# One threefold broadcast load of the key stack in place of three loads

**Profile.** One profiled execution on the slowest core, in us unless ns is written; L12 is line 12 of the kernel. 1 busy time (PEld: TensorE's weight loads), 2 busy tenths in 40 slices (PEclk: granted clock), 3 DMA queues, 4 the chain that ended last, 5 costly groups with the idle time before them and its releaser, 6 DMA issues. The chain is left out here.

```text
span 2534.5 us, 37035 instructions
## 1 busy us (share of the span) xinstructions
PE 2114.8 (83%) x13706; PEld 1248.4 (49%) x13716; DVE 1609.2 (63%) x3495; ACT 1422.4 (56%) x2088; POOL 780.9 (31%) x426
## 2 busy tenths in 40 slices
PE   4999999999999826668727786999979747999798
PEld 2666666666666522612313543444446633444367
DVE  5888788787877456631356654777623586877324
ACT  3777777777777552379661343466654152666551
POOL 3777787776867301142102203100000022000000
PEclk8999999999999957889958897799999876999999
DMA  2000000000000050062050211211010003110100
GB/s 74 1 5 1 3 5 1 1 6 1 1 3 1 1 170 1 23 153 51 3 168 1 72 45 46 73 40 40 10 34 1 1 8 89 50 39 21 35 1 18
DMA packets 43910, 82.11 MB, mean 32 GB/s; under 512 B 8963, under 2 KB 17811, under 8 KB 40723
## 3 DMA queue, kind: packets, MB, share of 16 engines
q1 hardware_dynamic: 43730, 79.74, 11.4%
HBM read 64.09 MB, written 14.88 MB: 31 GB/s over the span
## 5 line engine op out<-in xcount | busy, mean ns | idle before, releaser
L800 ACT ACTIVATE probs<-psum_banks 128x1024 f32<-128x1024 f32 (+3 forms) x544 | 442.6, 864 | 298.9 <-PE psum_banks L670 233.2
L1231 POOL TENSOR_SCALAR l0a_rows<-l0a_rows,l0a_rinv 128x1024 f32<-128x1024 f32 x160 | 454.4, 2845 | 188.3 <-DVE l0a_rinv L1193 184.5
L879 DVE TENSOR_REDUCE neg_max<-psum_banks 128x1 f32<-128x512 f32 (+3 forms) x672 | 406.1, 659 | 163.8 <-PE psum_banks L702 100.4
L1181 DVE TENSOR_REDUCE l0a_nmax<-psum_banks 128x1 f32<-128x1024 f32 x256 | 312.5, 1221 | 139.9 <-PE psum_banks L1075 138.0
L666 PE MATMUL psum_banks<-q_stack,k_stack 75*128 75x512 bf16 (+7 forms) x1216 | 284.0, 338 | 53.5 <-ACT probs L800 26.4
L1127 ACT ACTIVATE l0a_rows<-psum_banks,l0a_nmax 128x1024 f32<-128x1024 f32 x256 | 285.8, 1116 | 60.8 <-DVE l0a_nmax L1181 59.4
L698 PE MATMUL psum_banks<-k_stack,q_stack 72*128 72x128 bf16 (+3 forms) x1024 | 250.4, 326 | 47.7 <-DMA q_stack<-q_parts 42.1
L1089 PE MATMUL psum_banks<-packed,l0a_rows 128*128 128x128 f32 x2048 | 267.2, 274 | 2.0 <-POOL l0a_rows L1231 0.9
L1074 PE MATMUL psum_banks<-l0a_kh,l0a_qw 128*128 128x512 f32 x512 | 242.9, 474 | 21.5 <-POOL l0a_qw L1220 13.7
L1089 PEld LDWEIGHTS psum_banks<-packed,l0a_rows 128*128 128x128 f32 x2048 | 239.2, 141 | 42.3 <-issue 4.8
L686 PE MATMUL psum_banks<-probs,v_ones 128*32 128x512 f32 (+3 forms) x2432 | 240.3, 506 | 10.0 <-ACT o_sum L771 6.5
(11 more groups left out here) (285 smaller groups left out, 3475.3 us busy)
## 6 DMA issues: line engine op xcount, KB each, us to landing
q_stack<-q_parts SPq DMA_DIRECT2D x24, 576.0 KB
k_stack<-k_parts SPq DMA_DIRECT2D x48, 192.0 KB
qkv<-in_l0f_w SPq DMA_DIRECT2D x6, 1024.0 KB, 5.4
moe_b<-in_l0f_b SPq DMA_DIRECT2D x32, 128.0 KB, 3.7
k_stack<-k_eight SPq DMA_DIRECT2D x16, 256.0 KB
l1f_w<-in_l1f_w SPq DMA_DIRECT2D x16, 256.0 KB, 4.6
q_stack<-q_parts SPq DMA_DIRECT2D x32, 96.0 KB
q_parts<-parts SPq DMA_DIRECT2D x12, 256.0 KB
```

Of the source, the lines that this page charges most:

```text
L800: act.activation(S.Pt[:, U % PBUFS, 2 * half:2 * half + 2, c0:HALF], PS[:, bank:bank + 2, c0:HALF], ACT.Exp).then_inc(exp_done, 1)
L879: dve.tensor_reduce(out, scores, AX, ALU.max, negate=True).then_inc(job_read, 1)
L1181: dve.tensor_reduce(R.nmax4[:, s % 4:s % 4 + 1], scores(s), AX, ALU.max, negate=True).then_inc(max_done, 1)
L1231: rows_divided.mark(pool.tensor_scalar(R.Pr[:, s % RING, :], R.Pr[:, s % RING, :], R.rinv4[:, s % 4:s % 4 + 1], None, ALU.mult))
```

**Starting point.**

- median of 3 runs: 2538.54 us (2536.24 to 2539.44)
- the profiled execution: 2536.24 us, span 2534.5 us
- TensorE, matmuls: 2114.8 us busy (83%)
- VectorE: 1609.2 us busy (63%)
- ScalarE: 1422.4 us busy (56%)
- GpSimd: 780.9 us busy (31%)
- DMA: 43910 packets, 82.11 MB, mean 32 GB/s

**Computes.**

```python
q = q.reshape(b, t, H, hd).transpose(0, 2, 1, 3)        # H = 16, hd = 8; k and v alike
att = jnp.einsum('bhqd,bhkd->bhqk', q, k) / jnp.sqrt(jnp.asarray(hd, x.dtype))
att = jnp.where(causal, att, jnp.asarray(-jnp.inf, att.dtype))
att = jax.nn.softmax(att, axis=-1)
y = jnp.einsum('bhqk,bhkd->bhqd', att, v)
y = y.transpose(0, 2, 1, 3).reshape(b, t, c)
```

**Modification.** One load with a source of four dimensions `[3, 24, 4, keys]`, the first with a step of zero, writes the 72 partitions of K that three loads of 24 partitions wrote. The number of increments that TensorE awaits for each group falls from 64 to 32 with it.

```diff
-    rows_of_stack, per_group, per_batch = (75, 64, 96) if use_max else (64, 128, 176)
+    rows_of_stack, per_group, per_batch = (75, 32, 96) if use_max else (64, 128, 176)
...
                 if use_max:
                     k_rows = short_keys(S, b, keys)[:, :, h0:h0 + 4, :].rearrange("d j h t -> (d j) h t")
                     q_rows = S.q_parts[b, :, :, h0:h0 + 4, :].rearrange("j d h t -> (j d) h t")
-                    for copy in range(3):
-                        sp.dma_start(S.Kst[24 * copy:24 * (copy + 1), at, :], k_rows).then_inc(loaded[g % SLOTS], 16)
+                    sp.dma_start(S.Kst[0:72, at, :], k_rows.unsqueeze(0).to_broadcast([3, 24, 4, keys])).then_inc(loaded[g % SLOTS], 16)
                     sp.dma_start(S.Qst[0:72, at, :], q_rows.unsqueeze(1).to_broadcast([24, 3, 4, T])).then_inc(loaded[g % SLOTS], 16)
```

**Predicted.** The matrix, vector and scalar engines were taken to set the pace, except at three first-load waits. Sooner issues (0.8 us) and a more even transfer (1 us) gave about 2 us off 2538.5: 2536.5 us, range 2532 to 2541.

**After the run.** Change in run time: +0.63%.

The kernel with the merged load took 2552.85 us (2546.31 to 2554.87, 6 runs) against 2536.98 us before it (6 runs): a ratio of 1.0063, 95% interval 1.0052 to 1.0076, about 16 us slower. The profiled execution has a span of 2553.4 us, 18.9 more than before.

What follows compares the result with a forecast made beforehand.

Steps and rivals of the forecast that it cites:

- The transfer could be spread more evenly.: First loads of stages: DMA share falls from 0.79 to 0.66 in last 3 us; 0.79 throughout would save 0.5 us.
- the 1 us: Total gain claimed from spreading the first load's transfer evenly: 0.5 us less, in two stages.
- The rival: Zero-step-outermost source puts K on few DMA engines: 8 to 10 us more in two starts, 2557 us; chance 0.10.
- Two issues fewer give 0.3 us at each start, 0.8 us in all: First loads of the three row-maxima stages: Q is issued 0.3 us sooner, three starts give 0.8 us.
- 21 of the 24 merged loads are off the path.: Three row-maxima stages: TensorE waits only for each stage's first load, 42.1 us over three times; other loads give nothing.
- The pace of the engines stays.: Rest of the row-maxima stages: matrix, vector and scalar engines set the pace, which the change leaves as it is.

**Why the prediction was wrong.**

**The outcome.** No change worth measuring was forecast (2536.5 us), and the kernel became 0.63% slower (2552.85 against 2536.98 us). The main cause: the new source has the three copies outermost, and a load is spread over DMA engines by its outermost step. All 72 rows of K then went through 3 of 16 engines, where three loads of 24 rows had used 12 (both numbers are worked out, from the DMA share and from the packet counts below). In the two stages with 1024 keys TensorE waits for the first load, and it started 4.4 and 4.8 us later after the first issue. The second group's load, in time before, came 1.5 and 1.2 us late. That is 11.9 us, less the 0.6 us by which the small load of the stage with windows let TensorE start sooner: its waits for these loads grew from 42.1 to 53.4 us. Three things show the cause: one merged load with 24 outermost, which writes the same bytes with the rows of K in another order, took 2536.16 us (ratio 0.999); the three loads kept, but each with 3 outermost, took 2559.07 us (1.0083); and the DMA share at the end of the changed load was 0.18, or three of sixteen.

**"The transfer could be spread more evenly."** This step failed, and its sign was wrong. It read a fall of the DMA share from 0.79 to 0.66 before the change as an uneven spread that one load could mend, worth 0.5 us in each of two stages, and gave no reason why the new source would be spread evenly. In its place the two starts came 4.4 and 4.8 us later. The outermost step of the source decides. Even the good form gave none of the 1 us: with 24 outermost the merged load started TensorE 9.86 us after the first issue, just as the three loads did.

Of the Trainium skill, the page "DMA: Bandwidth & Descriptors" states in its section "Why a DMA increments its semaphore by 16 and not by 1" that a load runs on the largest number of engines up to 16 that divides the outermost sizes of both its patterns. By that rule it is 12 for 24 rows, 6 for 6, and 3 for the changed one. The packets agree. The kernels with one load of 24, 6 or 3 outermost, with three loads of 3 outermost, and with the changed load from the third group on have 576, 720, 792, 648 and 594 packets fewer than the kernel before, exactly as it must be if each load adds one small packet for each engine so counted.

**The rival, with a chance of 0.10.** It was that the zero step outermost puts K on few engines, 2557 us in all. That was the mechanism, and it was given too little weight, though nothing in the rows spoke against it. Its size was off: 8 to 10 us at each start, against 4.4 and 4.8. Its own figures, 15 us for K on three engines where the whole load landed in 10, give 5 us, and it doesn't say where the rest comes from. It took 13 GB/s for each engine from a stretch where some twelve shared 165 GB/s; three alone moved 72 to 74 GB/s, 24 each. The 24 rows of 8 KB on one engine are 197 KB, 8 us at that rate. The rival also left out the second load of a stage and the clock below, and so came out near the total by errors that offset each other.

**"Two issues fewer give 0.3 us at each start, 0.8 us in all."** The issue was shorter as told: Q was issued 0.82 us after K began, not 1.19. How much of it reached the start depended on the load's size. In the stage with windows TensorE started 0.6 us sooner after the first issue (6.72 us, 7.36 before), and 0.5 us sooner with 24 outermost: more there than the 0.3 us forecast. In the two stages with 1024 keys, even with the load well spread, it started after 9.86 and 10.55 us against 9.86 and 10.49: nothing. So the sum of 0.8 us was not far off, but in the wrong places.

**"21 of the 24 merged loads are off the path."** Nearly: 19 are. The second group's load in the stages with 1024 keys had a slack of about 3 us. This is an estimate: 4.4 and 4.8 us of delay, if it is as late as the first, less the 1.5 and 1.2 that were waited for. With the merged load from the third group on only, the kernel took 2537.82 us (ratio 1.0001).

**"The pace of the engines stays."** This missed some 4 to 5 us. The median rose by 15.9 us, and the waits by 11.3. In the MoE that ends the kernel (a mixture-of-experts block; its router chooses the experts), whose instructions are the same, the first 32 matmuls, the 32 of the router and 16 more took 4.7 us longer after the change (second fence) than before it (first):

```profile
2407.57 15.47 PE L1721 MATMUL psum_banks<-x_norm_t,l1f_w 128*128 128x512 f32 x32 [1.52 <-PEq L69]
2422.88 3.63 PE L1741 MATMUL psum_banks<-packed,x_norm_t 128*128 128x8 f32 x32
2426.37 7.11 PE L1721 MATMUL psum_banks<-x_norm_t,l1f_w 128*128 128x512 f32 x16
```
```profile
2421.72 16.82 PE L1720 MATMUL psum_banks<-x_norm_t,l1f_w 128*128 128x512 f32 x32 [1.53 <-PEq L69]
2438.38 4.34 PE L1740 MATMUL psum_banks<-packed,x_norm_t 128*128 128x8 f32 x32
2442.57 9.77 PE L1720 MATMUL psum_banks<-x_norm_t,l1f_w 128*128 128x512 f32 x16
```

The granted clock in the stretches of the router's matmuls and of the 16 behind them, first before (1.00, the 2.4 GHz level), then after the change:

```profile
2422.88:2426.37 3.49, 3.49 (x34) 3.49 (x32) 0.00 (x0) 0.60 (x1) 0.00 (x0) 1.00 0.00 0
2426.37:2433.48 7.11, 7.11 (x18) 2.94 (x17) 1.62 (x8) 5.14 (x7) 0.00 (x0) 1.00 0.00 0
```
```profile
2438.38:2442.57 4.19, 4.19 (x33) 4.19 (x32) 0.00 (x0) 0.60 (x1) 0.00 (x0) 0.83 0.00 0
2442.57:2452.34 9.77, 9.77 (x17) 3.93 (x17) 1.62 (x8) 5.14 (x7) 0.00 (x0) 0.73 0.00 0
```

TensorE is busy all the time, and yet part of both stretches ran at the lower level of 1.2 GHz: the clock fell while the router's narrow matmuls ran, as two shorter stretches among them show:

```profile
2439.72:2441.22 1.50, 1.50 (x15) 1.50 (x15) 0.00 (x0) 0.00 (x0) 0.00 (x0) 0.96 0.00 0
2441.22:2442.72 1.50, 1.50 (x9) 1.50 (x9) 0.00 (x0) 0.00 (x0) 0.00 (x0) 0.50 0.00 0
```

In the first 32 matmuls the clock also rose later: it was at the lower level for the first 3.0 us before, and for more than 4.5 us after the change. None of this needs the uneven load. A kernel with K's loads as before and only small awaited loads ahead of the first two, which delayed TensorE by 11.0 us in all, took 2555.15 us (ratio 1.0068), 17 us more, and had 16.90, 4.25 and 9.86 us in the same place. So the delay is enough, and no harm of the uneven load beyond it shows. Of the Trainium skill, the page "TensorE: Matmul & The Clock Gate", section "What's actually happening", states that the gate sets the clock by how busy TensorE has been recently, and that its watching runs freely and isn't reset when a kernel starts. The trace bears on this in part: the same work was granted 1.00 in one kernel and 0.73 in the other, with another start. But the profile counts TensorE as busy throughout before the clock fell, so it doesn't show the lesser activity that would make it fall.

**What stays open.** In the last MoE the three profiles with both late loads of a stage (two with 3 outermost, one with the delay) needed 30.9 to 31.0 us for those three rows, five others 26.2 to 27.9. In the MoE between the two stages, two of eight had 26.2 to 26.7 and six 30.9 to 31.1, among them kernels with no delay. So the profiled span's further 4.8 us in the middle can't be put down to the change, and why a later start meets the fall of the clock in the last one isn't shown. Nor is it shown that the 4.7 us of that one profile stand for the median, though the waits and they add up to it (11.3 + 4.7 = 16.0 us, measured 15.9).

Also open is how the later start splits. With the changed load most of the transfer begins about 2.5 us after the first issue in the two stages, and about 0.5 us before the change. No run separates this from the small number of engines; with 24 outermost it began about 1 to 1.5 us after the issue, and TensorE's start was no later.

**What to carry to other kernels.**

Before a DMA is merged or given a broadcast source, look at its outermost step: put the dimension that divides well (24, not 3) outside and the copies inside, or leave the loads apart. Read the DMA share at the tail of a load that is waited for as a count of sixteenths, and look at only those loads: here 18 loads on three engines cost nothing that showed, and four that TensorE waited for longer cost 12 us of waiting and the kernel 16 us. A shorter issue is worth little where a large load ends the wait: two issues fewer gave nothing with 1024 keys, and 0.5 to 0.6 us with 128.

**What the runs showed of the hardware.**

- A single DMA engine moved 24 GB/s when three of them worked (74 GB/s at a share of 0.18), but only 13 to 17 when some twelve or thirteen did (165 GB/s at 0.79, 214 GB/s at 0.80). Cutting K's engines from 12 to 3 so lengthened the time from the first issue to TensorE's start by about half (9.86 to 14.64 us), not fourfold.
- Three loads of 24 rows with 3 outermost took 2.37 us to issue at the first start of the stage with windows, and 1.13 us with 24 outermost.
- Ahead of the first load, two small awaited loads moved K's issue by 3.6 and 3.3 us but TensorE's start by only 2.5 and 2.9: the wait from issue to start shrank from 10.49 to 9.43 us in one stage and from 9.86 to 9.51 in the other. Why wasn't tried.
- A delay of 11.0 us made the kernel 17 us slower. In its profile unchanged work in the last MoE took 4.8 us longer, with TensorE's clock at the lower level for longer.
